# Mixture of experts: centroids in the shared expert's padding, its group made two chunks ahead, affinities turned in blocks and bounced through DRAM

## The chip, the core and the metric

The kernel runs on one core of a Trainium2 chip. A core has five engines with instruction streams of their own: TensorE (PE, matrix products out of SBUF into PSUM), VectorE (DVE), ScalarE (ACT), GpSimd (POOL) and SyncE (SP, which here only issues DMAs). They meet through semaphores. The metric is the device time of one execution in microseconds; lower is better.

## What is computed

Two layers over x of 128 sequences of 64 tokens with 128 features, 8192 tokens. Layer 0 is cross attention (16 heads) and then a mixture of 64 experts with a shared one; layer 1 is an attention by correlation and a product with ternary weights. The change is in layer 0's experts and their routing:

```python
def _L0_ffn_ref(x, centroids, expert_biases, Ws_up, Ws_down, W_up, W_down):   # x is normalised before
    shared = jax.nn.silu(xf @ Ws_up) @ Ws_down                                # hidden size 64
    aff = xf @ centroids.T                                                    # 64 affinities a token
    biased = aff + expert_biases
    _, idx = jax.lax.top_k(biased, TOP_K)                                     # 8 of 64
    w = jax.nn.sigmoid(jnp.take_along_axis(aff, idx, axis=1))
    w = w / (jnp.sum(w, axis=-1, keepdims=True) + 1e-08)
    cw = jnp.zeros((T, E), dtype=x.dtype).at[jnp.arange(T)[:, None], idx].add(w)
    h = jax.nn.silu(jnp.einsum('td,edf->etf', xf, W_up))
    y = jnp.einsum('etf,efd->etd', h, W_down)
    routed = jnp.einsum('etd,te->td', y, cw)
    return shared + routed
```

## The kernel before

The tokens are taken in 16 chunks of 512 (4 tiles of 128). Every expert is computed for every token and weighted by its gate, which is zero for those not chosen. `experts` (line 1065) walks 16 x 17 = 272 steps written out one after the other; step n does group i = n mod 17 of its chunk. Groups 0 to 15 hold four experts each, as two pairs of 128 rows; group 16 (`FULL`) is the shared expert alone, whose hidden size of 64 is filled up to 128 rows by loading `Ws_up` twice (line 247), so that the lower half can carry the correction of its hidden values.

Numbers are split into a high and a low part (`xh`, `xl`, `wuh`, `wul`, `mh`, `ml`), and a product is the sum of three products of the reduced type. In a step TensorE issues the up products of group i (`up`, lines 1384 to 1386, six of 512 columns, three for the shared group) and the down products of the group three steps earlier (`down`, lines 1400 to 1404, six; the shared group's are lines 1394 and 1395, two). In step 2 the order is turned round. ScalarE takes SiLU in place (line 1349; the shared group's is line 1347) and, one step later, casts the gated product to its high part (line 1357; shared group 1355). VectorE multiplies by the gates (line 1272) and makes the low part (line 1283; shared group 1281), which GpSimd does for groups 4, 5, 7, 10 and 14 (line 1172). Three PSUM buffers (`pu`) and three each of `m`, `mh` and `ml` go round. Down products add up in `py`, which VectorE turns in blocks in step 2 of the next chunk (`y_turn`, line 1239); the first down product of that chunk, in step 3, waits for it (`y_out`).

Between these steps, in places given by hand with the group's number, each engine does the routing of the next chunk, c + 1 (class `Routing`): the token rows come back from DRAM (`load_rows`, SP, group 13), ScalarE casts them (`high_part`, line 903, group 0), GpSimd makes the low part (`low_part`, line 910, group 1), TensorE makes the affinities (`affinities`, line 916, four fp32 products in group 1, token-major, into `e_pt`), ScalarE copies them and takes tanh (`affinities_out`, lines 921 and 922, group 2), GpSimd adds the biases (`bias`, line 937), VectorE picks the top eight and ScalarE and GpSimd work out the gates, which go to DRAM (`store`, line 1049, ScalarE's queue) and come back spread over 64 partitions (`spread_gates`, line 1038, two DMAs a group, issued by SP as soon as the buffer of four groups earlier is free). GpSimd normalises chunk c + 3 in step 12 (`ChunkNorm.norm`), VectorE turns it in blocks (`turn_rows`, line 854), SP stores it (`store_rows`, line 863). The sums go the same way (`store_sums`, `load_sums`, lines 879 and 885).

All engines run their streams in order, SP's too: `at_least` and `wait_apart` put a semaphore wait ahead of the next instruction, and whatever stands behind it on that engine waits as well.

## Time and profile before

| | us |
|---|---|
| median of 3 runs (lowest, highest) | 1216.21 (1215.54, 1216.51) |
| the profiled execution | 1213.49 |
| its span, first to last instruction | 1211.7 |
| its experts' loop, about | 284 to 1032 |

The span lies inside the profiled execution's own time, 1.8 us shorter. Rows below are of that execution. A row of a timeline has the start, the duration, the engine, the line, the operation, the output tile and its inputs with their shape, and in brackets the idle time of the engine before it with what ended it. A duration of a matmul is longer than the distance to the next one, because they overlap: the distance of two starts is what a product costs. An "x2" is two instructions drawn together. "SPq" and "ACTq" are the DMAs that these engines issue.

### The profile page before, as it was taken

The page shows a single profiled execution, that of the slowest core. Times are in us where ns is not written, and L with a number is a line of the kernel's source. Part 1 is how long each engine was busy: PE and PEld are TensorE (multiplying, and loading weights), DVE is VectorE, ACT ScalarE, POOL GpSimd, SP SyncE. Part 2 cuts the span into 40 slices and gives each one's busy share as a digit, 9 for nine tenths or more (in the row PEclk, how much of TensorE's full clock was granted, in tenths as well). Part 3 has the DMA queues.
Part 4 walks back from the last instruction along what each step waited for, and adds up shares of the span by engine and source line. Part 5 has one row for each costly group of instructions (what it writes and reads, how often), then busy time and mean ns, then how long its engine had stood idle before and what let it go on. Part 6 is the DMA issues. An engine that isn't in the chain of part 4 may idle for free. (4 is left out here: it accounts for less than half of the span.)

```text
span 1211.7 us, 28530 instructions
## 1 busy us (share of the span) xinstructions
PE 1185.2 (98%) x9747; PEld 973.4 (80%) x9747; DVE 1086.3 (90%) x2087; ACT 914.6 (75%) x1599; POOL 741.8 (61%) x801
## 2 busy tenths in 40 slices
PE   8999999999999999999999999999999999999987
PEld 6887887777888888888888888888888887799976
DVE  7999999997889989999999989989898897789996
ACT  6899998887777777777776776777777777777762
POOL 5667677865554755755746746656555523477783
PEclk9999999999999999999999999999999999999999
DMA  7411111107797898897898888988878877110004
GB/s 167 98 33 30 34 31 32 33 16 182 185 225 195 200 223 193 197 230 191 191 231 193 208 215 196 216 200 201 217 194 200 208 189 164 43 33 28 23 1 140
DMA packets 115896, 175.27 MB, mean 145 GB/s; under 512 B 21824, under 2 KB 79240, under 8 KB 115784
## 3 DMA queue, kind: packets, MB, share of 16 engines
q1 hardware_dynamic: 106992, 169.60, 58.1%
q10 hardware_dynamic: 8792, 4.26, 1.2%
q8 instruction: 60, 0.98, 0.4%
q14 instruction: 52, 0.43, 0.1%
HBM read 159.92 MB, written 13.89 MB: 143 GB/s over the span
## 5 line engine op out<-in xcount | busy, mean ns | idle before, releaser
L1172 POOL TENSOR_TENSOR e_ml<-e_m,e_mh 128x1024 fp32r<-128x1024 f32 x80 | 192.2, 2410 | 148.4 <-ACT e_mh L1357 148.4
L1349 ACT ACTIVATE shared<-shared 128x1024 f32<-128x1024 f32 x171 | 172.9, 1011 | 128.3 <-PE shared L1386 127.0
L1357 ACT CAST e_mh<-e_m 128x1024 fp32r<-128x1024 f32 x256 | 267.3, 1044 | 0.7 <-DVE e_m L1272 0.7
L1272 DVE TENSOR_TENSOR e_m<-shared,raw 128x1024 f32<-128x1024 f32 x171 | 207.9, 1216 | 36.8 <-ACT shared L1349 32.7
L1283 DVE TENSOR_TENSOR e_ml<-e_m,e_mh 128x1024 fp32r<-128x1024 f32 x176 | 225.5, 1281 | 10.5 <-ACT e_mh L1357 10.5
L1400 PE MATMUL e_py<-e_mh,wdh 128*128 128x512 f32 x512 | 203.2, 397 | 0.0
L1401 PE MATMUL e_py<-e_mh,wdl 128*128 128x512 f32 x512 | 201.8, 394 | 0.0
L1404 PE MATMUL e_py<-e_ml,wdh 128*128 128x512 f32 x512 | 161.2, 396 | 0.9 <-DVE e_ml L1283 0.8
L1384 PE MATMUL shared<-r_xh,wuh 128*128 128x512 f32 x349 | 138.2, 396 | 0.1
L1386 PE MATMUL shared<-r_xl,wuh 128*128 128x512 f32 x349 | 138.1, 396 | 0.0
L1385 PE MATMUL shared<-r_xh,wul 128*128 128x512 f32 x349 | 138.0, 395 | 0.0
L1349 ACT ACTIVATE e_pu<-e_pu 128x1024 f32<-128x1024 f32 x85 | 86.0, 1012 | 62.6 <-PE e_pu L1386 62.6
L1272 DVE TENSOR_TENSOR e_m<-e_pu,raw 128x1024 f32<-128x1024 f32 x85 | 103.3, 1215 | 15.0 <-ACT e_pu L1349 13.5
L1404 PEld LDWEIGHTS e_py<-e_ml,wdh 128*128 128x128 f32 x512 | 96.1, 188 | 24.9 <-DVE e_ml L1283 1.3
L1400 PEld LDWEIGHTS e_py<-e_mh,wdh 128*128 128x128 f32 x512 | 96.3, 188 | 23.9
L1401 PEld LDWEIGHTS e_py<-e_mh,wdl 128*128 128x128 f32 x512 | 96.3, 188 | 22.5
L662 PEld LDWEIGHTS pob<-vx,pT 128*64 128x64 f32 x2048 | 66.1, 138 | 28.1 <-issue 26.9
L277 DVE TENSOR_REDUCE mx<-shared 128x16 f32<-128x1024 f32 x64 | 76.8, 1200 | 2.9 <-PE shared L606 2.4
L1384 PEld LDWEIGHTS shared<-r_xh,wuh 128*128 128x128 f32 x349 | 65.6, 188 | 16.2 <-DVE e_m L1272 0.6
L1386 PEld LDWEIGHTS shared<-r_xl,wuh 128*128 128x128 f32 x349 | 65.6, 188 | 15.9
L1385 PEld LDWEIGHTS shared<-r_xh,wul 128*128 128x128 f32 x349 | 65.6, 188 | 15.7
L282 DVE TENSOR_TENSOR prob<-shared,mx 128x1024 f32<-128x1024 f32 x64 | 77.7, 1214 | 0.3 <-issue 0.2
(260 smaller groups left out, 2791.2 us busy)
## 6 DMA issues: line engine op xcount, KB each, us to landing
raw<-gates_scratch SPq DMA_DIRECT2D x512, 256.0 KB, 5.3
x_res<-in_x_dram SPq DMA_DIRECT2D x64, 64.0 KB, 1.8
xcT<-in_ctxT_dram SPq DMA_DIRECT2D x64, 64.0 KB, 2.0
held<-in_ctx_dram SPq DMA_DIRECT2D x32, 128.0 KB, 2.1
y_scratch<-held SPq DMA_DIRECT2D x60, 64.0 KB
raw<-y_scratch SPq DMA_DIRECT2D x15, 256.0 KB, 7.1
x_scratch<-r_xc SPq DMA_DIRECT2D x56, 64.0 KB
raw<-x_scratch SPq DMA_DIRECT2D x14, 256.0 KB, 7.5
```

Source lines behind the costliest of these rows:

```text
L282: nc.vector.tensor_tensor(prob[:, r % 2].rearrange("p (g h) k -> p g h k", h=4), ps, by_group(mx[:, r % 2, :]).unsqueeze(3).to_broadcast([ ...
L1172: nc.gpsimd.tensor_tensor(flat(ml[k][:]), flat(m[k][:]), flat(mh[k][:]).bitcast(F32), ALU.subtract).then_inc(m_low[1], 1)
L1272: nc.vector.tensor_tensor(flat(m[r % 3][:]), flat(pu[r % 3]), flat(gt[i % SPREAD]), ALU.mult).then_inc(gated, 1)
L1283: nc.vector.tensor_tensor(flat(ml[k][:]), flat(m[k][:]), flat(mh[k][:]).bitcast(F32), ALU.subtract).then_inc(m_low[0], 1)
L1349: nc.scalar.activation(flat(pu[k]), flat(pu[k]), ACT.Silu).then_inc(silued, 1)
L1357: nc.scalar.copy(flat(mh[k][:]), flat(m[k][:])).then_inc(m_high, 1)
L1384: nc.tensor.matmul(pu[k][:, j, :], cst["wuh"][:, w], xh[:, b, :], start=True, stop=False)
L1385: nc.tensor.matmul(pu[k][:, j, :], cst["wul"][:, w], xh[:, b, :], start=False, stop=False)
L1386: ins = nc.tensor.matmul(pu[k][:, j, :], cst["wuh"][:, w], xl[:, b, :], start=False, stop=True)
L1400: nc.tensor.matmul(py[:], cst["wdh"][:, w], mh[k][:, j, :], start=(i == 0 and j == 0), stop=False)
L1401: nc.tensor.matmul(py[:], cst["wdl"][:, w], mh[k][:, j, :], start=False, stop=False)
L1404: ins = nc.tensor.matmul(py[:], cst["wdh"][:, w], ml[k][:, j, :], start=False, stop=False)
```

## The change

- The lower half of the shared group's padding is loaded with the transposed centroids, an input of its own, in place of the second `Ws_up`. The three up products of the shared group then give the shared hidden values in rows 0 to 63 and the affinities, expert-major, in rows 64 to 127.
- The shared group of step 16 of chunk c works on the tokens of chunk c + 2 (none in the last two chunks). Its hidden values stay in one of three `hidden` buffers until chunk c + 2's down products. Chunks 0 and 1 get theirs by `extra` in steps 5 and 8 of chunk 0. ScalarE takes the shared SiLU twice, once for each half of the partitions.
- VectorE turns the affinities in 32 x 32 blocks out of PSUM (`turn_affinities`, step 16), ScalarE's queue stores them (`store_affinities`), SP loads them token-major in step 4 of its order (`load_affinities`); ScalarE's tanh and GpSimd's bias addition of step 2 read what was loaded. TensorE's affinity products and ScalarE's copy remain for chunk 1 only.
- For that the tokens of chunk c + 2 are needed a chunk earlier: `load_rows` moves from SP's group 13 to 9 (chunk 0: 15 to 11), `high_part` from group 0 to group 10 of the chunk before (chunk 0: 12), `low_part` from group 1 to group 12. In chunk 0 `turn_rows` moves from step 5 to 4, `store_rows` from groups 10 to 13 to groups 7 and 8.
- The centred rows (`xc`) move into a free part of `held`, the turned sums into `held`'s next part. Semaphores that were never used in this loop go.

```diff
-                    13: [(raw[:, 0, E // 2 * P + k * FH:E // 2 * P + (k + 1) * FH], dram["Ws_up"]) for k in range(2)] +
+                    13: [(raw[:, 0, E // 2 * P + k * FH:E // 2 * P + (k + 1) * FH], dram[name])
+                         for k, name in enumerate(("Ws_up", "centT"))] +
...
+        self.affT = self.uv.rearrange("p u j e -> p (u j e)")[E:]
+        self.aff_blocks = self.aff.rearrange("p j e -> p (j e)")
+        self.aff_scratch = nc.dram_tensor("affinities_scratch", (E, 512), F32, kind="Internal").ap()
...
+    def turn_affinities(self, dve, p_aff, c):
+        at_least(dve, self.a_stored, 16 * (c - 2))
+        self.nc.vector.transpose(self.affT, p_aff).then_inc(self.a_turned, 1)
+    def store_affinities(self, eng, c):
+        at_least(eng, self.a_turned, c - 1)
+        eng.dma_start(self.aff_scratch, self.affT).then_inc(self.a_stored, 16)
+    def load_affinities(self, sp, c):
+        at_least(sp, self.a_stored, 16 * (c - 1))
+        at_least(sp, self.biased_done, c)
+        at_least(sp, self.aff_out, c)
+        for h in range(2):
+            place = self.aff_scratch[32 * h:32 * h + 32].rearrange("k (j r) -> j k r", j=4)
+            sp.dma_start(self.aff_blocks[:, h * P:(h + 1) * P], place).then_inc(self.a_loaded, 16)
+    def tanh_of(self, act, c):
+        at_least(act, self.a_loaded, 32 * (c - 1))
+        self.nc.scalar.activation(self.natural(self.th), self.by_halves(), ACT.Tanh, scale=0.125).then_inc(self.aff_out, 1)
+    def bias_loaded(self, pool, c):
+        at_least(pool, self.a_loaded, 32 * (c - 1))
+        eb = self.cst["eb"][:].unsqueeze(1).to_broadcast([P, 4, E])
+        self.nc.gpsimd.tensor_tensor(self.natural(self.biased), self.by_halves(), self.natural(eb), ALU.add).then_inc(self.biased_done, 1)
...
+                        if i == 1 and first:
+                            routing.low_part(pool, 1, 1)
+                        if i == 2 and first:
+                            routing.bias(pool, 1)
+                        if i == 2 and not first:
+                            routing.bias_loaded(pool, c + 1)
...
+                    if i == 12 and exists(c + 2) and not first:
+                        routing.low_part(pool, c + 2, (r // GROUPS + 2) % 3)
                     if i == 12 and exists(c + 3):
                         norm(c + 3)
+                    if i == 12 and first:
+                        routing.low_part(pool, 2, 2)
...
+                    if i == 4 and c > 0 and exists(c + 1):
+                        routing.load_affinities(sp, c + 1)
-                    if i == (15 if c == 0 else 13) and exists(c + 2):
+                    if i == (11 if c == 0 else 9) and exists(c + 2):
                         routing.load_rows(sp, c + 2)
...
+                    if live(n, 0, turns) and i == FULL and ahead(chunk(0)):
+                        at_least(dve, up_done, nth(n))
+                        routing.turn_affinities(dve, pu[r % 3][E:, 0, :], chunk(0) + 2)
+                    if first_of(n) and i in (8, 11):
+                        c = 0 if i == 8 else 1
+                        at_least(dve, extra_high, c + 1)
+                        again = hidden[c][FH:, :]
+                        nc.vector.tensor_tensor(again, yT[FH:, :], again.bitcast(F32), ALU.subtract).then_inc(extra_low, 1)
...
-                            nc.scalar.activation(m[k][:, 0, :], pu[k][:, 0, :], ACT.Silu).then_inc(silued, 1)
+                                nc.scalar.activation(m[k][0:FH, 0, :], pu[k][0:FH, 0, :], ACT.Silu)
+                                nc.scalar.activation(m[k][FH:, 0, :], pu[k][0:FH, 0, :], ACT.Silu).then_inc(silued, 1)
...
-                            nc.scalar.copy(mh[k][:, 0, :], m[k][:, 0, :]).then_inc(m_high, 1)
+                            nc.scalar.copy(hidden[(chunk(1) + 2) % 3], m[k][:, 0, :]).then_inc(m_high, 1)
...
-                    if i == 0 and not first:
-                        routing.high_part(act, c + 1, (r // GROUPS + 1) % 3)
-                    if i == (3 if first else 2):
-                        routing.affinities_out(act, pt_aff, c + 1)
+                    if i == FULL and exists(c + 2):
+                        routing.store_affinities(act, c + 2)
+                    if i == (12 if first else 10) and exists(c + 2):
+                        routing.high_part(act, c + 2, (r // GROUPS + 2) % 3)
+                    if first and i == 3:
+                        routing.affinities_out(act, pt_aff, 1)
+                    if not first and i == 2:
+                        routing.tanh_of(act, c + 1)
...
+                def extra(c):
+                    at_least(pe, routing.x_low, c + 1)
+                    at_least(pe, routing.aff_out, 2)
+                    at_least(pe, extra_silued, c)
+                    w = slice(2 * FULL * P, 2 * FULL * P + FH)
+                    nc.tensor.matmul(p_extra[0:FH, :], cst["wuh"][:, w], xh[:, c, :], start=True, stop=False)
+                    nc.tensor.matmul(p_extra[0:FH, :], cst["wul"][:, w], xh[:, c, :], start=False, stop=False)
+                    nc.tensor.matmul(p_extra[0:FH, :], cst["wuh"][:, w], xl[:, c, :], start=False, stop=True).then_inc(extra_up, 1)
...
+                        nc.tensor.matmul(py[:], cst["wdh"][:, pairs[0][1]], hidden[c % 3], start=False, stop=False)
+                        nc.tensor.matmul(py[:], cst["wdl"][:, pairs[0][1]], hidden[c % 3], start=False, stop=True).then_inc(down_done, 1)
...
+                            if (r - RING) % GROUPS == FULL and ahead(chunk(RING)):
+                                at_least(pe, routing.a_turned, chunk(RING) + 1)
+                        if i == FULL and ahead(chunk(0)):
+                            at_least(pe, routing.x_low, chunk(0) + 3)
+                            up(n, i, r % 3, (r // GROUPS + 2) % 3)
...
-                    if i == (3 if first else 1) and exists(c + 1):
-                        routing.affinities(pe, pt_aff, c + 1)
+                    if first and i == 3:
+                        routing.affinities(pe, pt_aff, 1)
+                    if first and i in (5, 8):
+                        extra((i - 5) // 3)
```

## Rows read from the trace of the kernel before

**Rows 1.** The page's part 1: busy us of each engine, share of the span, instructions.

```profile
PE 1185.2 (98%) x9747; PEld 973.4 (80%) x9747; DVE 1086.3 (90%) x2087; ACT 914.6 (75%) x1599; POOL 741.8 (61%) x801
```

**Rows 2.** Busy us by chunk: length, PE, PEld, DVE, ACT, POOL, clock, DMA.

```profile
514.08:560.93 46.85, 46.85 (x206) 37.93 (x205) 42.98 (x66) 34.67 (x41) 28.49 (x21) 1.00 0.87 210
...
sum 562.30, PE 562.30 PEld 455.25 DVE 515.59 ACT 416.30 POOL 338.16; mean PE 46.86 PEld 37.94 DVE 42.97 ACT 34.69 POOL 28.18
```

**Rows 3.** TensorE's timeline over the start of the chunk at 514.08.

```profile
514.08 0.39 PE L1384 MATMUL shared<-r_xh,wuh 128*128 128x512 f32 x1
...
516.88 0.39 PE L1384 MATMUL e_pu<-r_xh,wuh 128*128 128x512 f32 x1
...
519.68 1.00 PE L916 MATMUL e_pt<-centT,raw 128*128 128x64 f32 x8
520.49 0.48 PE L1394 MATMUL e_py<-e_mh,wdh 128*128 128x512 f32 x1
520.80 0.39 PE L1395 MATMUL e_py<-e_mh,wdl 128*128 128x512 f32 x1
...
523.83 0.40 PE L1400 MATMUL e_py<-e_mh,wdh 128*128 128x512 f32 x1
...
535.96 0.63 PE L1404 MATMUL e_py<-e_ml,wdh 128*128 128x512 f32 x2
```

**Rows 4.** All instructions on the tile e_pt: duration min/median/max in ns, first and last.

```profile
L916 PE MATMUL e_pt<-centT,raw x120: 218/275/275, 290.1 to 942.1; 128*128 128x64 f32 x120
```

**Rows 5.** VectorE's timeline, first chunk (two rows) and the loop's end (one).

```profile
299.17 0.70 DVE L854 STREAM_TRANSPOSE r_xc<-r_xn 128x512 f32<-128x512 f32 x1
...
304.80 1.22 DVE L1272 TENSOR_TENSOR e_m<-e_pu,raw 128x1024 f32<-128x1024 f32 x1
...
1031.12 0.69 DVE L1281 TENSOR_TENSOR e_mh<-e_m,e_mh 64x512 fp32r<-64x512 f32 x1
```

**Rows 6.** VectorE's timeline over the start of the chunk at 514.08.

```profile
512.96 0.86 DVE L1253 BATCH_NORM_STATS2 e_y_st<-x_res 128x6 f32<-128x128 f32 x4
514.44 1.87 DVE L1283 TENSOR_TENSOR e_ml<-e_m,e_mh 128x1024 fp32r<-128x1024 f32 x1 [0.62 <-ACT e_mh L1357]
...
518.34 1.56 DVE L1281 TENSOR_TENSOR e_mh<-e_m,e_mh 64x512 fp32r<-64x512 f32 x1
...
522.20 0.71 DVE L1239 STREAM_TRANSPOSE held<-e_py 128x512 f32<-128x512 f32 x1
```

**Rows 7.** GpSimd's timeline over the same stretch.

```profile
512.81 2.42 POOL L1172 TENSOR_TENSOR e_ml<-e_m,e_mh 128x1024 fp32r<-128x1024 f32 x1 [2.49 <-ACT e_mh L1357]
...
518.04 1.30 POOL L910 TENSOR_TENSOR r_xl<-raw,r_xh 128x512 fp32r<-128x512 f32 x1
...
532.18 4.78 POOL L1172 TENSOR_TENSOR e_ml<-e_m,e_mh 128x1024 fp32r<-128x1024 f32 x2 [0.36 <-ACT e_mh L1357]
```

**Rows 8.** ScalarE's timeline over the same stretch.

```profile
512.88 0.60 ACT L1347 ACTIVATE e_m<-shared 128x512 f32<-128x512 f32 x1
513.37 1.04 ACT L1357 CAST e_mh<-e_m 128x1024 fp32r<-128x1024 f32 x1
...
524.49 0.38 ACT L921 COPY raw<-e_pt 128x256 f32<-128x256 f32 x1
524.75 0.40 ACT L922 ACTIVATE raw<-e_pt 128x256 f32<-128x256 f32 x1
```

**Rows 9.** DMAs issued at 556.4, at 560.8 and at 541 to 546.5: KB, median us to landing.

```profile
raw<-gates_scratch SPq DMA_DIRECT2D x2, 256.0 KB, 4.1
...
raw<-gates_scratch SPq DMA_DIRECT2D x1, 256.0 KB, 7.6
...
raw<-x_scratch SPq DMA_DIRECT2D x1, 256.0 KB, 8.5
```

**Rows 10.** DMA issues by ScalarE and SP at the end of that chunk, in their timelines.

```profile
553.51 0.59 ACTq L1049 DMA_DIRECT2D gates_scratch<-raw  x1
...
556.45 1.08 SPq L1038 DMA_DIRECT2D raw<-gates_scratch  x2
```

More of the change, by code:

```diff
@@ L835, in __init__ @@
         self.spread = [sem(f"r_spread{k}") for k in range(self.SPREAD)]
-        self.idle = {e: sem(f"r_idle_{e}") for e in ("dve", "act", "pool", "sp", "pe")}
+        self.idle = dict.fromkeys(("dve", "act", "pool", "sp", "pe"))
     def turn_in(self, pe, pt, c):
@@ L1108, in experts @@
         y_rooted = sem("e_y_rooted")
-        idle = {e: sem(f"e_idle_{e}") for e in ("dve", "act", "pool", "sp", "pe")}
+        idle = dict.fromkeys(("dve", "act", "pool", "sp", "pe"))
         low_by_pool = (4, 5, 7, 10, 14)
@@ L1115, in flat, with ahead, nth @@
             return t.rearrange("p a t -> p (a t)")
+        def ahead(c):
+            return c + 2 < chunks
+        def nth(n):
+            return n + 1 - (1 if n > (chunks - 2) * GROUPS + FULL else 0)
         def await_low(eng, i, c):
+            if i == FULL and not ahead(c):
+                return
             for q, groups in zip(m_low, (low_by_dve, low_by_pool)):
                 if i in groups:
-                    at_least(eng, q, c * len(groups) + groups.index(i) + 1)
+                    at_least(eng, q, c * len(groups) + groups.index(i) + 1 - (1 if groups == low_by_dve and c == chunks - 1 else 0))
         def await_gated(eng, i, c):
             if i == FULL:
-                at_least(eng, silued, c * GROUPS + GROUPS)
+                if ahead(c):
+                    at_least(eng, silued, nth(c * GROUPS + FULL))
             else:
@@ L1169, in step @@
                         k = (r - 1) % 3
-                        after(m_high, n)
+                        after(m_high, nth(n - 1))
                         after(down_done, n - 3)
@@ L1321, in step @@
                             y_aggregate(c - 1)
-                    if first and i == 5:
+                    if first and i == 4:
                         routing.turn_rows(dve, 2)
```

85 lines of the change are left out of this document (57 added, 28 removed).

## The prediction

> **What bounds the kernel now.** First the page: TensorE is busy 98% of the span and VectorE 90% [rows 1]. A busy TensorE may still be a stalled one, because its matmuls overlap, so the next view is the stage table: in the chunk that starts at 514.08 us TensorE has no idle time, VectorE 42.98 us of 46.85, ScalarE 34.67, GpSimd 28.49, at the full clock; the mean of twelve such chunks is the same, 46.86 [rows 2]. Then TensorE's own timeline: from the start of group 0 to that of group 1, twelve products of 512 columns, is 516.88 - 514.08 = 2.80 us, so one product per 0.2333 us [rows 3]. A chunk has 16 groups of twelve such products and one group of five, 197 in all, which is 45.97 us. The chunk lasts 46.85, and the missing 0.88 us stands in one place: the eight affinity products start at 519.68, the next one at 520.49, and the one after it 0.31 us later instead of 0.23. That is 0.81 + 0.08 = 0.89 us [rows 3]. So the experts' loop is paced by the issue of TensorE's products, and the affinities are the only part of a chunk that isn't a full 512-column product. In the text below S is the start of a chunk's group 0 on TensorE (514.08 in the rows).
>
> **TensorE: what goes.** The affinity products come 120 times, 8 for each of 15 chunks [rows 4]. The change keeps chunk 1's and drops those of chunks 2 to 15: 14 x 0.89 = 12.5 us off. The affinities are now rows 64 to 127 of the shared expert's three up products, which were issued anyway with a second copy of Ws_up in those columns: nothing added.
>
> **TensorE: what is moved.** Chunks 0 and 1 need their shared group made apart: 6 products in chunk 0, 6 x 0.2333 = +1.4 us. Chunks 14 and 15 have none to make ahead: 2 x 3 products off, -0.7 us each. Chunk 14's counts in full. Chunk 15's falls into the drain, where GpSimd's and VectorE's last corrections set the end, so I don't count it as such. What I count there is the shared group's correction, 0.69 us at 1031.12, which stood between VectorE's last ordinary correction and its first normalisation for the next stage [rows 5] and is gone. Between 0 and 0.7, I take 0.4. Together +1.4 - 0.7 - 0.4 = +0.3.
>
> **VectorE: +1 transpose a chunk.** The nearest row is the transpose of py out of PSUM, 0.71 us for as many columns; half of that if 64 partitions cost half [rows 6]. I take 0.7. It stands after the statistics that end at about 513.8 and ahead of group 15's correction, where VectorE now sits idle 0.62 us and then needs 1.87 us, part of it spent waiting: GpSimd's correction of group 14 runs beside it until 515.23 [rows 6, 7]. On ScalarE the shared SiLU becomes two of 64 partitions, 0.60 us each by the one of before (or 0.30), so group 15's cast ends 0.6 later, near 515.0 [rows 8]. VectorE's correction then starts there instead of at 514.44, waits for GpSimd until 515.23 as before, and ends some 0.1 us later at most. The transpose lies in idle time. Next, the shared group's own correction took 1.56 us at 518.34, with GpSimd's low part running at 518.04 beside it, against 0.69 in the drain [rows 5, 6, 7]. The low part leaves this place for group 12, so up to 0.87 us come back here. I take 0.4, because VectorE then waits for the next SiLU. What it costs if the cover is gone: the transpose of py ends at 522.91 and TensorE's first down product, which needs it, starts at 523.83, or 522.94 once the affinities are gone [rows 3, 6]. The margin is 0.03 us without the 0.4, 0.43 with it.
>
> **GpSimd.** The low part (1.30 us) goes to group 12, ahead of the normalisation. GpSimd has 2.49 us idle before group 14's correction [rows 7], which holds it. The bias addition now waits for the loaded affinities; queued behind it are the denominator and group 4's correction.
>
> **ScalarE.** One copy of 0.38 us goes, at a spacing of 0.26 [rows 8]; one SiLU comes. Queued behind its wait for the transposed affinities (about S+0.4) is the next chunk's first SiLU, which needs products that end at S+1.4: covered. The cast of the tokens moves to group 10 of the chunk before, and its load to SP's group 9. SP gets there when group 5 is gated, five groups or 14.0 us ahead of that cast; less two issues, 12.8 us remain, and such a load took 8.5 [rows 3, 9].
>
> **The bounce, the only new latency.** The transpose ends at about 512.96 + 0.86 + 0.7, S+0.4; the issue on ScalarE's queue ends at S+1.0. How fast a store is visible is shown by the gates' store: its second half is issued at 553.51 for 0.59 us, and SP, which waits for it, goes on at 556.45, 2.35 us after that [rows 10]. So the loads are issued from S+3.4 on, the second half a microsecond later. SP holds back group 4's gates meanwhile: they are issued about S+4.5 and land after 4.1 to 7.6 us [rows 9], by S+12.6, and are wanted five groups into the chunk, past S+14. No row shows a load of this shape. Its ends are those of the spread gates, 4.1 us and 7.6 us with four groups queued [rows 9]: S+8.0 to S+11.5; as it is a quarter of their size but queued behind them, I take S+9. ScalarE's tanh would start where the copy stands now, 524.49 - 0.89 or S+9.5 [rows 8]. If it starts later, everything behind it on ScalarE shifts, up to group 4's cast and with it GpSimd's correction that waits for it (532.18, two in 4.78 us, so 2.39 each, the first ending at 534.57), which TensorE wants at 535.96: 1.39 us, and 0.26 more from the copy that is gone [rows 3, 7, 8]. So TensorE stalls only when the loads land after S+11.2. I cost the bounce at 0; at the far end of 7.6 us it is 0.3 x 14 = 4 us.
>
> By the Trainium skill, DMA: Bandwidth & Descriptors, section "Why a DMA increments its semaphore by 16 and not by 1", a transfer is split over the largest number of engines, up to 16, that divides the slowest dimension on both sides. The load's are 4 and 128, so it would run on 4 engines, and as an estimate from that page its 64 KB would last as long as 256 KB on 16: no longer S+9 but the far end, S+11.5, and 4 us less gained, 1208 us for 1204.0. No row here shows how many engines a transfer uses.
>
> **The first chunk.** The rows of chunk 2 are now stored at groups 7 and 8 of SP's order, ahead of group 8's gates, and their transpose (299.17 before) moves about 1.2 us up. The stores then end near 299.6 and gates 8 follow; with 4.1 us they land at about 304.3, and are wanted at 304.80 + 0.7 for the three extra products [rows 5, 9]. Cost 0; at 7.6 us it is 2.3 us, once.
>
> **Sum.** -12.5 + 0.3 = -12.2 us, against the profiled execution's own 1213.49 us: 1201.3. That execution is 2.7 us below the median of the runs, 1216.21, so I carry the difference over: 1204.0 us.
>
> **The rivals.** (1) Late loads, faster by less: a landing at S+11.5 to S+12.0 stalls TensorE 0.3 to 0.8 us in each of 14 chunks and gives 1208 to 1215. For it: the queue is full at this point. Against it: only 128 KB are behind that queue, whose last transfer, issued by S+0.5, is in by about S+8.
> (2) Late loads, slower: the same place, from the point where the stall is dearer than 0.89 us, a landing after S+12.1. A pair that takes the 8.5 us of the tokens' load [rows 9] from a store seen 1 us later than the gates' one lands at S+13.4: 2.2 x 14 = 31 us, less 12.2, 1235 us.
> (3) VectorE becomes the bound at the chunk's edge: if the transpose isn't hidden, py is freed up to 0.7 us late, less 0.03: 14 x 0.7 = 9.8 us given back, 1214 us; with half of it, 1209. For it: VectorE has only 3.9 us spare a chunk [rows 2]. Against it: the 0.62 us and the 0.87 us named above.
> (4) It doesn't do what it says: TensorE's 0.89 us turn into a wait for something else in the same place (the shared group's tokens, the turned affinities' buffer): 1216.
>
> **How the numbers follow.** Forecast 0.70, its own range 1202 to 1206; rival 1 0.11; rival 2 0.07; rival 3 0.08; rival 4 0.04. The likeliest is 1204.0. Low end: the drain in full and the runs' own spread of half a microsecond, 1202. High end: the forecast with the first chunk's 2.3 us and 0.3 us a chunk of rival 1 or 3, 1210; this leaves out the worse half of rivals 1 and 3 and all of 2 and 4, just under 0.2. A change under 0.2% (2.4 us) can't be told from none here. Faster by more: 0.70 + most of rivals 1 and 3 = 0.87; within: 0.06; slower: 0.07.
>
> **What would show it.** Right: chunks of 45.96 us, no affinity products but chunk 1's, TensorE without idle time between the chunks, the group after them starting 0.2333 us on. Rival 1 or 2: ScalarE's tanh waits for a DMA past S+11 and TensorE's ml products of group 4 wait for GpSimd. Rival 3: the first down product of a chunk waits for VectorE's transpose of py. The shared correction near 0.7 us instead of 1.56 shows the moved low part right. Wrong altogether: chunks at 46.8 us or more.

## The result, and the profile after

The changed kernel is slower: 1243.59 us, median of 4 runs (1240.76 to 1245.62), against 1215.88 for the kernel before (1215.41 to 1216.51); ratio 1.0226, 95% interval 1.0205 to 1.0247. The forecast was 1204.0. The profiled execution took 1243.17 us, with a span of 1241.4.

The page of the changed kernel, first part; it answers to [rows 1]:

```profile
span 1241.4 us, 28405 instructions
PE 1193.0 (96%) x9635; PEld 955.3 (77%) x9635; DVE 1068.5 (86%) x2101; ACT 928.0 (75%) x1601; POOL 721.6 (58%) x801
```

TensorE has 112 instructions fewer (14 x 8 affinity products), and its share falls, as VectorE's and GpSimd's do: they wait. The stage table of the changed kernel says where; its columns are those of [rows 2]. The first line is one chunk, the second is chunks 2 to 13:

```profile
721.60:771.70 50.10, 47.30 (x199) 36.44 (x197) 41.53 (x68) 35.62 (x41) 27.08 (x21) 1.00 0.80 195
...
380.30:968.20 587.90, 566.82 (x2366) 437.74 (x2365) 497.56 (x797) 426.52 (x481) 317.98 (x236) 1.00 0.82 201
```

Twelve chunks take 587.90 us, 48.99 each, where each took 46.85. From chunk 1's start to chunk 14's, 331.8 to 968.2, 27.3 us are lost; chunk 0 is 1.4 us longer, as forecast; chunk 14 is 0.8 shorter, where the forecast had 0.89 + 0.7 = 1.6; what follows chunk 15's start takes 227.2 us, 0.3 less. (Another 2.1 us go in the first stage, which the change doesn't touch; in the traces of this case chunk 0 starts anywhere from 283.2 to 287.8 us.) TensorE's timeline of the changed kernel, where the affinities stood in [rows 3]:

```profile
724.56 0.63 PE L1513 MATMUL e_py<-e_ml,wdh 128*128 128x512 f32 x2
725.03 0.39 PE L1502 MATMUL e_py<-e_hidden,wdh 128*128 128x512 f32 x1
725.26 0.40 PE L1503 MATMUL e_py<-e_hidden,wdl 128*128 128x512 f32 x1
```

Two products in 0.47 us and the next at once: the 0.89 us are gone, as said. The list of waits of the changed kernel (engine, tile and line, what it waited for: sum in us, times, longest) shows what came in their place:

```profile
POOL raw L962 <- DMA raw<-affinities_scratch: 116.1, 14, 11.5
...
ACT e_mh L1437 <- DVE e_m L1350: 63.6, 72, 2.3
DVE e_m L1350 <- DMA raw<-gates_scratch: 53.1, 60, 2.1
...
ACT raw L957 <- DMA raw<-affinities_scratch: 46.8, 14, 4.5
```

Two of them are DMAs that come late on the path: VectorE's multiplication waits for the gates 60 times (2 times and 1.0 us before), ScalarE's tanh waits in each of 14 chunks. (GpSimd's wait, the longest, stood at 82.1 us for the tanh in the kernel before, and e16_all4 below keeps 95.8 us of it at no cost.) One such place in the timelines of SP, ScalarE and VectorE (S, the start of group 0 on TensorE, is 719.40):

```profile
717.35 5.98 SPq L1078 DMA_DIRECT2D raw<-gates_scratch  x8
728.03 1.15 SPq L947 DMA_DIRECT2D raw<-affinities_scratch  x2
729.23 1.13 SPq L1078 DMA_DIRECT2D raw<-gates_scratch  x2
...
721.05 0.50 ACTq L938 DMA_DIRECT2D affinities_scratch<-raw  x1
...
732.97 0.42 ACT L957 ACTIVATE raw<-raw 128x256 f32<-128x256 f32 x1 [3.93 <-DMA raw<-affinities_scratch]
...
734.33 1.23 DVE L1350 TENSOR_TENSOR e_m<-shared,raw 128x1024 f32<-128x1024 f32 x1 [3.28 <-ACT shared L1429]
```

The store is issued at 721.05, S+1.65 (about S+0.5 in the forecast), and SP goes on only at 728.03, 6.98 us later; after the gates' store it took 2.94 [rows 10]. Group 4's gates leave at 729.23, S+9.8 (S+4.5 in the forecast), and the slower of the two lands 5.4 us after its issue, at S+15.7 (S+12.6); the tanh starts at S+13.6 (S+9.5). The line of the store, over all 14:

```profile
L938 ACTq DMA_DIRECT2D affinities_scratch<-raw x14: 493/499/520, 330.7 to 967.6; - x14
...
DMA to landing us min/median/max: 5.3/6.3/7.4
```

### The profile page after: what moved, and what is told of

Its sections match the earlier page's. It is cut to its first block and busy times, and to the rows that moved or that the text cites. A ratio compares the mean times of both kernels' runs of the same rounds, so it can differ in the third digit from the quotient of the medians.

```text
span 1241.4 us, 28405 instructions
## 1 busy us (share of the span) xinstructions
PE 1193.0 (96%) x9635; PEld 955.3 (77%) x9635; DVE 1068.5 (86%) x2101; ACT 928.0 (75%) x1601; POOL 721.6 (58%) x801
## 5 line engine op out<-in xcount | busy, mean ns | idle before, releaser
L1513 PE MATMUL e_py<-e_ml,wdh 128*128 128x512 f32 x512 | 166.1, 405 | 16.3 <-DVE e_ml L1361 11.4
L1513 PEld LDWEIGHTS e_py<-e_ml,wdh 128*128 128x128 f32 x512 | 90.9, 188 | 57.0 <-DVE e_ml L1361 24.6
L1429 ACT ACTIVATE e_pu<-e_pu 128x1024 f32<-128x1024 f32 x85 | 85.6, 1007 | 27.8 <-PE e_pu L1480 23.8
L283 DVE TENSOR_TENSOR prob<-shared,mx 128x1024 f32<-128x1024 f32 x64 | 77.7, 1214 | 0.3 <-issue 0.2
L962 POOL TENSOR_TENSOR raw<-raw,eb 128x256 f32<-128x256 f32 x14 | 10.3, 739 | 116.1 <-DMA raw<-affinities_scratch 116.1
```

Source lines behind the costliest of these rows:

```text
L283: nc.vector.tensor_tensor(prob[:, r % 2].rearrange("p (g h) k -> p g h k", h=4), ps, by_group(mx[:, r % 2, :]).unsqueeze(3).to_broadcast([ ...
L1429: nc.scalar.activation(flat(pu[k]), flat(pu[k]), ACT.Silu).then_inc(silued, 1)
L1513: ins = nc.tensor.matmul(py[:], cst["wdh"][:, w], ml[k][:, j, :], start=False, stop=False)
```

## The experiments

### The order on SP and the place of the tanh

First theory A: the store comes late because eight gate transfers are in the DMA engines ahead of it; that holds SP, and with it the gates of group 4 on, and the tanh. Rivals: B, the engines can't carry the changed chunk in any order; C, only the late tanh matters. Times within a chunk are counted from here on, in the expectations too, from T, the start of the chunk's first SiLU, 2.2 us after S (721.60 above). The diffs are against the changed kernel where nothing else is said.

```diff
-        at_least(sp, self.a_stored, 16 * (c - 1))
+        older = c if c == 2 else c - 1                      # e1_stale
+        at_least(sp, self.a_stored, 16 * (older - 1))
...
-                    if i == 4 and c > 0 and exists(c + 1):  # e2_behind5
-                        routing.load_affinities(sp, c + 1)
                     routing.spread_gates(sp, (r // GROUPS) % 3, i)
+                    if i == 5 and c > 0 and exists(c + 1):
+                        routing.load_affinities(sp, c + 1)
...
-                    late = 1 if first else 0                # e3_late1, on each engine; e4_both: this and e2_behind5
+                    late = 1
```

> What is changed: the scratch has three slots and SP loads the affinities that were stored one chunk earlier, so from chunk 3 on each chunk is routed by the affinities of the chunk before it. All instructions, bytes and queue places stay; only the fresh store no longer releases the loads. Theory A (the store that becomes visible 5.3 to 7.4 us after issue holds SP in front of group 4's gates, and ScalarE's tanh behind the loads): both waits go; the waits of e_m on gates_scratch fall from 53 us to under 10, those of tanh from 47 us to under 5, and the time is 1204 to 1209 us. Theory B (the engines or the DMA queues can't carry the changed chunk, whatever the order): 1235 to 1245 us. Theory C (only the tanh's wait matters): also 1204 to 1209; the next two kernels part A from C.

> What is changed: SP waits for the store and issues the two affinity loads behind the gates of group 5, and no longer ahead of those of group 4. Theory A: group 4's and 5's gates leave SP at once, so the waits of e_m on gates_scratch fall from 53 us to under 15; the tanh is released as late as in the changed kernel or up to 0.5 us later, which keeps 1 to 2.5 us a chunk: 1220 to 1238 us. Theory B: 1235 to 1245. Theory C (the gates' waits are only the echo of the late tanh): no gain, 1240 to 1250 us.

> What is changed: the chain from the tanh on (tanh, squares, fourth powers, bias added to what was loaded, denominators, gates turned, gates stored) stands one group later in every chunk, as it does in chunk 0 already; the loads keep their place on SP. Theory A: the tanh has 3.1 us more, so its wait falls from 47 us to under 15, but the gates of groups 4 to 11 stay late: 1222 to 1238 us. Theory C (the tanh alone): 1204 to 1210 us. Theory B: 1235 to 1245.

> What is changed: both of the former two, the loads behind group 5's gates and the chain from the tanh on one group later. Theory A: neither the gates nor the tanh come late; 1204 to 1210 us, 6 to 12 us under the kernel before. Theory B: 1235 to 1245. Theory C: no faster than with the later chain alone.

Measured, against a kernel before of 1215.88: e1_stale 1245.01 us, e2_behind5 1263.72, e3_late1 1271.65, e4_both 1262.34. All miss what A expected. B's range holds for the first alone, at its upper end; the other three are slower than any of the theories said. In e1_stale SP isn't held (from chunk 2 on the first load leaves by T+2.5, not at T+4.2 to T+6.9), and yet the tanh starts as late, at T+10.2 or after, and the gates wait as long:

```profile
DVE e_m L1352 <- DMA raw<-gates_scratch: 56.5, 66, 2.1
...
ACT raw L958 <- DMA raw<-affinities_scratch: 46.0, 14, 4.1
```

The loads end when the engines get to them, whenever they are issued. In e2_behind5 the gates are on time (0.5 us of waits) but the loads come still later (69.8 us of tanh waits); in e3_late1 the tanh's wait falls, if only to 20.8 us, but gates stored a group later come late (94.0 us); e4_both has 75.6 us of tanh waits and 7.4 for the gates. So a late tanh can cost as much as late gates: e2_behind5 loses 48 us with its gates on time. Whoever goes first delays the other, which looks like work that is queued for, and not like an order that was missed.

### Fewer bytes, an earlier start, no bounce

```diff
-                    routing.spread_gates(sp, (r // GROUPS) % 3, i)
+                    routing.spread_gates(sp, (r // GROUPS) % 3, i, 16 if c > 0 and i < 4 else FH)   # e5_quiet
...
-                        if i == 9 + late:                   # e6_early; the other slots of the tail likewise
+                        if i == (10 if first else 8):
                             routing.weights(pool, nc.gpsimd, "pool", c + 1)
...
-        at_least(act, self.a_loaded, 32 * (c - 1))          # e7_nobounce, e8_traffic
-        self.nc.scalar.activation(self.natural(self.th), self.by_halves(), ACT.Tanh, scale=0.125)
+        self.nc.scalar.activation(self.natural(self.th), self.natural(self.aff), ACT.Tanh, scale=0.125)
```

> What is changed: from chunk 1 on, the gates of groups 0 to 3 are spread to 16 of 64 partitions in each half (the other 48 keep what an earlier group left there), so the eight transfers that stand ahead of the bounce carry a quarter of their bytes. Nothing else moves. Theory D (the 8 gate transfers, 2 MB, keep all 16 DMA engines full until about 9 us after the chunk's start, and the bounce's store and loads, whenever issued, end with them; the tanh is late by that, the next gates are stored late by that, and so the next 2 MB start late): the store lands in under 4.5 us instead of 5.3 to 7.4, the loads by 7 us into the chunk, the tanh starts at its slot of about 8 to 9.5 us instead of 10.2 to 11.9; time 1203 to 1210 us. Theory F (the bounce is slow by itself: small rows, two trips through memory): store still over 5 us, tanh at 10 or later, 1232 to 1245 us.

> What is changed: from chunk 1 on, the tail of the gate chain (reciprocals, weights, sums, gates, their turn, their store) stands one group earlier; the tanh, squares and fourth powers keep their place. Theory D: the gates are stored 2.9 us earlier, so the 2 MB start and end about 2.9 us earlier against the next chunk's start; the loads land by 8 us, the tanh finds them, the loop closes the other way; waits of e_m on gates_scratch under 15 us, tanh waits under 15 us, time 1204 to 1214 us, under the kernel before. Theory G (the bounce's bytes and small rows are more than the DMA engines can carry beside the gates): still over 1230 us. Theory F: tanh still at 10 us or later, 1225 us or more.

> What is changed: the bounce is left out, neither store nor loads; the tanh and the bias of every chunk from 2 on read the affinities of chunk 1, which stay in SBUF, so the routing of chunks 2 to 15 is that of chunk 1. The fold into the shared group, the turning on VectorE, the moved row loads and every slot stay. Theories D, F and G: all of the loss is in the bounce, 1202 to 1208 us. Theory H (another part of the change costs too: the row loads two groups after one another, the new order on POOL and ACT): 1212 us or more.

> What is changed: the bounce runs in full, store, SP's wait for it and both loads, but lands in a tile aside; the tanh and the bias read the affinities of chunk 1 as in the kernel without a bounce, and so never wait for it (the squares wait for the store, long done). Theory D: with the tanh on time the gates are stored on time and the 2 MB are through early, so SP's wait is short; 1203 to 1212 us. Theory A (SP's wait in front of group 4's gates is a loss by itself): waits of e_m on gates_scratch over 30 us, 1215 to 1235 us. Theory G: 1225 us or more.

Measured, against 1216.45: e5_quiet 1201.62, with chunks of 45.96 us and the store landing in 2.3 us; the bounce isn't slow by itself, F falls. That is close to D's 1203 to 1210; but with fewer gate rows every DMA engine has less to do, so this run doesn't tell D's loop from a plain shortage of engines. e6_early 1242.69, far from D's 1204 to 1214, but it is no test of D's loop: the gates' store is issued 11.3 us ahead of the next chunk's T on average (9.0 in the changed kernel), and group 0's gates still leave SP no earlier (4.2 us ahead of that T, 4.1 in the changed kernel): they follow the store's second issue by 6.6 us, and no longer by 4.4. The earlier start never came about. e7_nobounce 1210.14, between the 1202 to 1208 of D, F and G and the 1212 or more of H; e8_traffic 1239.48: with nobody waiting for its data the bounce still costs 29 us, and the tanh's wait 4 us on top of that (the changed kernel takes 1243.59). As the whole explanation C falls. e7_nobounce also keeps 38.9 us of waits for gates, where the kernel before had 1.0 us, though no byte more is moved: its chunks, 46.55 us on average, are only shorter. (The profiled execution is the slowest of its four, 1207.63 to 1213.62.)

### Standing still, or traffic

```diff
+        older = c if c == 2 else c - 1                      # e9_nohold: on e8_traffic
+        at_least(sp, self.a_stored, 16 * (older - 1))
...
-                    if not first and i == 2:                # e10_behind4; loads behind i == 4
+                    if not first and i == 4:
                         routing.tanh_of(act, c + 1)
...
-        self.aff_scratch = nc.dram_tensor("affinities_scratch", (E, 512), F32, kind="Internal").ap()
+        self.aff_scratch = nc.dram_tensor("affinities_scratch", (2, 4, 32, P), F32, kind="Internal").ap()   # e12_wide, e13_wideonly
...
-            place = self.aff_scratch[32 * h:32 * h + 32].rearrange("k (j r) -> j k r", j=4)
-            sp.dma_start(self.aff_blocks[:, h * P:(h + 1) * P], place).then_inc(self.a_loaded, 16)
+            sp.dma_start(self.aff_blocks[:, h * P:(h + 1) * P],
+                         self.aff_scratch[h].rearrange("j k r -> (j k) r")).then_inc(self.a_loaded, 16)
```

> What is changed: as in the run whose bounce lands aside (tanh and bias read chunk 1's affinities and wait for no DMA), but SP's loads read the affinities stored a chunk earlier, from three slots, so SP does not stand in front of group 4's gates either. Store and loads still move their bytes. Theory A2 (of the 29 us between the kernel without a bounce and the one whose bounce lands aside, SP's standing still is the cause: DMA engines idle, then a backlog that never clears): 1208 to 1216 us, waits of e_m on gates_scratch at most 45 us. Theory I (the loads' 256 rows of 512 B run on few DMA engines, and the gates behind them land with the slowest): 1225 us or more, those waits over 60 us.

> What is changed: the whole change, computed in full, with the loads behind group 4's gates on SP instead of ahead of them, and the start of the routing chain closed up from chunk 1 on: tanh and bias at group 4 (was 2), squares 5, fourth powers and denominators 6, top 5, marks 6 and 7, the first two reciprocals at 7; from the last reciprocals on every slot stays. So SP's wait stands in front of nothing that is due before about 5.5 us into the chunk, and the tanh has 5.3 us more. Theory A2: tanh waits under 10 us, gates' waits at most 45 us, 1206 to 1218 us. Theory I: the gates' waits stay over 60 us, 1225 us or more.

> What is changed: as the kernel with the loads behind group 4's gates and the chain closed up, and the affinities' scratch laid out so that each load reads one block of 128 rows for 128 partitions (slowest dimension 128 on both sides, was 4); the store becomes two of 256 rows of 512 B in all. Theory I: the loads spread over all DMA engines, no ring falls behind: 1204 to 1212 us, and 10 us or more under the kernel without the new layout. Theory A2: no difference from it by more than 3 us.

> What is changed: the changed kernel with only the new layout of the affinities' scratch (each load 128 rows for 128 partitions); the loads stay ahead of group 4's gates, tanh and chain in their old slots. Theory I: the loads land 2 to 3 us earlier, gates' waits under 35 us: 1208 to 1225 us. Theory A2: SP still stands still until the store lands: 1235 us or more.

Measured, against 1214.78: e9_nohold 1233.94, e10_behind4 1232.41, e12_wide 1221.81 (10 runs, 1216.46 to 1224.80), e13_wideonly 1243.03. Traffic alone, without SP's wait and without the tanh's, costs 23.8 us over e7_nobounce, with 84.2 us of waits for the gates; A2 falls. The same bytes laid out for more engines give 10.6 us back (e10_behind4 to e12_wide), which is for theory I, though 1221.81 lies above the 1204 to 1212 that it expected. e13_wideonly is a plain miss of I: there the tanh starts earlier, at T+8.3 to T+10.8, and the time stays; SP still holds the gates back, 76.4 us of waits.

### Four DMA engines

How many engines a transfer uses can be read after all. First from the semaphores: in the trace of the kernel before, the DMAs write the semaphore of the tokens' stores 280 times for 56 stores, 5 times each, and that of the sums' stores 300 times for 60; for each spreading of gates and each load of tokens' rows or sums it is 16 times. Of the five writes of an affinity load in the changed kernel one comes 1.0 us after the issue and four from 2.5 us on. The affinities' store has 16; stores and loads in the new layouts all have 16. The gates' stores share a semaphore with one earlier transfer, 166 writes for 31, which fits 5 and 16 as well. Second from a stretch in which nothing but small rows is under way. The DMA view of the kernel before, from 571.9 to 573.1 us (the busy share of the 16 engines in 40 slices, in tenths; then rows and share):

```profile
DMA  0040012122232322333222232222223223222322
...
DMA packets 169, 0.09 MB, mean 72 GB/s; under 512 B 8, under 2 KB 168, under 8 KB 169
...
q1 hardware_dynamic: 169, 0.09, 25.8%
```

168 small rows are queued back to back, and the share stays near a quarter: 0.258 x 16 = 4.1 engines. In the stage table of the kernel before, the 10 us around a chunk's start show the other kind, the gates' 4 KB rows, on all of them:

```profile
560.00:570.00 10.00, 10.00 (x49) 8.24 (x48) 9.07 (x15) 5.79 (x8) 4.74 (x5) 1.00 0.99 229
```

By the Trainium skill, DMA: Bandwidth & Descriptors, section "Rules for kernel authors", an outermost dimension of fewer than 16 confines a whole transfer to at most so many engines; the section "Why a DMA increments its semaphore by 16 and not by 1" adds that they are the lowest-numbered ones. The 25.8% and the five writes agree with the first. That it is always the same four no row shows by number, but the DMA records speak for it: from 400 to 900 us in the kernel before, at least one 512 B row is under way for 115 us, and more than five of them are for 6.1 us of that, never more than eight, although such transfers are issued in pairs; in e15_allwide, where all but the gates' stores are laid out anew, more than five are under way in 87 of 185 us, up to 24. Transfers on different fours would have run beside one another.

In the kernel before, ten transfers a chunk have a slowest dimension of 4: four stores of token rows, four of sums, two of gates, 10 x 128 rows of 512 B. Counted in the trace's DMA records from 400 to 900 us, a 4 KB row takes 271 ns on average, a 512 B row 29, a 2 KB row 152. One of the four then works, per chunk, 128 x 0.271 (gates) + 320 x 0.0294 (small rows) + 16 x 0.152 (two wide loads) = 34.7 + 9.4 + 2.4 = 46.5 us of 46.85. The other twelve work 37.1. The bounce adds 64 x 0.0294 + 4 x 0.14 = 2.5 us to each of the four. (The expectation of e14_rows puts the gates at 36.5 us and the sum at 47.8; counted, it is 34.7 and 46.5.) These sums are estimates, and half a microsecond in them means little: up to 22 rows are under way at once on 16 engines, so records overlap, and a 4 KB row takes 263 to 281 ns on average from kernel to kernel. This is theory J, and these are its tests:

```diff
-            place = self.x_scratch[32 * b:32 * b + 32].rearrange("i (a r) -> a i r", a=4)     # e14_rows; y_scratch likewise
-            sp.dma_start(place, self.x_turned[:, b * P:(b + 1) * P]).then_inc(self.x_stored, 16)
+            sp.dma_start(self.x_scratch[b], self.x_turned[:, b * P:(b + 1) * P]).then_inc(self.x_stored, 16)
...
-        sp.dma_start(self.xs.rearrange("p a r -> p (a r)"), self.x_scratch).then_inc(self.x_loaded, 16)
+        for b in range(4):
+            sp.dma_start(self.xs[32 * b:32 * b + 32], self.x_scratch[b].rearrange("(a i) r -> i a r", a=4)).then_inc(self.x_loaded, 16)
...
+                        for h in range(2):                                                     # e17_bnarrow, on the kernel before
+                            sp.dma_start(routing.aside[:, h * P:(h + 1) * P], entry.ctx[4 * c:4 * c + 4, 32 * h:32 * h + 32]).then_inc(routing.eps_preset, 16)
...
+                            sp.dma_start(routing.aside[:, h * P:(h + 1) * P], entry.ctx[4 * c + h]).then_inc(routing.eps_preset, 16)   # e18_bwide
```

> What is changed: the changed kernel, computed in full, its bounce and all its slots as they are; only the older bounces of the tokens' rows and of the sums are laid out anew in memory, so that each of their eight 64 KB stores a chunk writes one block of 128 rows from 128 partitions (its slowest dimension was 4), and each load becomes four of 32 partitions. Theory J (transfers whose slowest dimension is 4 run on four DMA engines only, always the same; these four carry 4 KB gate rows like the others and the small rows besides, by rows of the trace before 36.5 us of gates + 320 rows x 0.029 us + 2 us = 47.8 us of a chunk's 46.85, so they were full before the change, and the bounce's 64 rows a chunk on each made the loss): waits of e_m on gates_scratch fall from 53 us to under 15; 1203 to 1214 us. Theory G (all DMA engines are full, whatever the split): no gain beyond 5 us, 1238 us or more; six more issues on SP may make it worse.

> What is changed: computed in full; all three bounces (tokens' rows, sums, affinities) in the layout whose slowest dimension is 128 or 32, the affinities' loads behind group 4's gates and the start of the routing chain closed up. Theory J: 1202 to 1208 us, gates' waits under 5 us, no tanh waits, chunks of 45.96 us. Theory G: no better than 1216 us, what the kernel with a wide affinities' bounce alone and the same slots gave at its best.

> The kernel before, with nothing of the change, plus two loads of 64 KB a chunk (chunks 1 to 14) that land in a tile nobody reads, issued by SP ahead of group 4's gates with no wait for a store; each has 4 x 32 rows of 512 B, slowest dimension 4. Theory J: the four engines get 64 more rows each, 1.9 us a chunk: gates' waits rise from 1 us to over 40, 1230 to 1245 us. Theory G or a cause in the change's own slots: 1214 to 1222 us.

> The kernel before with the same two extra loads a chunk, same bytes and same 512 B rows, but 128 rows for 128 partitions (slowest dimension 128). Theory J: 16 rows an engine, half a microsecond a chunk: 1215 to 1224 us, and 12 us or more under the other. Theory G: the same time as the other within 3 us.

Measured, against 1216.68: e14_rows 1218.97 (10 runs, 1214.51 to 1221.20), e16_all4 1204.31 (1203.18 to 1205.21), e17_bnarrow 1236.94, e18_bwide 1218.99. Two loads that nobody waits for, added to the kernel before, cost 20 us when they are narrow and about 2 us when they are wide (interval of the ratio 0.9997 to 1.0035), with the same bytes and rows. Their waits for the gates, and TensorE's for VectorE behind them, e17_bnarrow first:

```profile
DVE e_m L1278 <- DMA raw<-gates_scratch: 76.0, 85, 2.4
...
PE e_py L1410 <- DVE e_ml L1289: 14.2, 18, 1.2
```

```profile
DVE e_m L1278 <- DMA raw<-gates_scratch: 48.3, 56, 2.1
...
PE e_py L1410 <- DVE e_ml L1289: 0.8, 1, 0.8
```

The wide loads too make VectorE wait for gates, but that hardly reaches TensorE. G, for which both had to cost the same, falls.

e14_rows relieves the four and leaves the bounce as it is. The gates are on time, as J expected; the time misses its 1203 to 1214, because J left out the tanh, which is what is left:

```profile
ACT raw L958 <- DMA raw<-affinities_scratch: 30.2, 14, 3.0
...
DVE e_m L1351 <- DMA raw<-gates_scratch: 2.2, 4, 0.9
```

e16_all4 has both cured, within J's 1202 to 1208. Its page, and two of its chunks in the stage table:

```profile
span 1202.9 us, 28506 instructions
PE 1177.2 (98%) x9635; PEld 963.9 (80%) x9635; DVE 1079.8 (90%) x2101; ACT 924.8 (77%) x1601; POOL 727.4 (60%) x801
```

```profile
560.97:606.93 45.96, 45.96 (x198) 37.03 (x197) 42.85 (x68) 35.32 (x41) 26.97 (x20) 1.00 0.91 213
652.90:698.86 45.96, 45.96 (x198) 37.03 (x197) 42.35 (x68) 35.27 (x40) 27.87 (x20) 1.00 0.92 210
```

In these two chunks TensorE is without idle time, 45.96 us each; ratio to the kernel before 0.9897, interval 0.9875 to 0.9919. The mean share of the DMA engines is now 0.92, above the 0.82 of the slow kernel.

The sum for one of the four engines, beside the mean chunk of the profiled execution from chunk 1's start to chunk 14's (TensorE's own bound is 46.85 us in the kernels on before, 45.96 in the others; a profiled execution lies up to 5.1 us from its kernel's median, 0.4 us a chunk):

| kernel | the four work, us | chunk, us |
|---|---|---|
| before | 46.5 | 46.85 |
| after | 46.5 + 2.5 = 49.0 | 48.95 |
| e7_nobounce | 46.5 | 46.55 |
| e9_nohold | 49.0 | 48.48 |
| e10_behind4 | 49.0 | 48.12 |
| e12_wide | 46.5 + 32 x 0.0294 = 47.4 | 47.07 |
| e17_bnarrow | 46.5 + 64 x 0.0294 = 48.4 | 48.75 |
| e18_bwide | 46.5 + 16 x 0.0294 = 47.0 | 47.02 |
| e5_quiet | 49.0 - 24 x 0.271 = 42.5 | 45.97 |
| e16_all4, e15_allwide | 34.7 + 224 x 0.0294 = 41.3 | 45.99, 46.05 |
| e19_brows | 34.7 + 192 x 0.0294 = 40.3 | 46.85 |
| e14_rows | 34.7 + 256 x 0.0294 + 0.6 = 42.8 | 46.77 |
| e1_stale, e6_early, e8_traffic | 49.0 | 49.02, 48.69, 48.43 |
| e13_wideonly | 47.4 | 48.89 |
| e2_behind5, e3_late1, e4_both | 49.0 | 50.07, 50.96, 49.92 |

Down to e19_brows the chunk follows the sum within 0.9 us where the sum lies above TensorE's bound, and is TensorE's where it lies below. In the rest SP's wait or the late tanh can come on top: up to 2.0 us a chunk over the sum in e3_late1, 1.5 in e13_wideonly, and 0.8 over TensorE's bound in e14_rows.

### What is left

e15_allwide has the three layouts of e16_all4 and every slot of the changed kernel; e19_brows has on the kernel before the new layouts of the tokens' rows and of the sums, whose part is

```diff
-            place = self.y_scratch[32 * a:32 * a + 32].rearrange("k (b r) -> b k r", b=4)
-            sp.dma_start(place, yT[:, a * P:(a + 1) * P]).then_inc(self.y_stored, 16)
+            sp.dma_start(self.y_scratch[a], yT[:, a * P:(a + 1) * P]).then_inc(self.y_stored, 16)
...
+        for a in range(4):
+            sp.dma_start(self.y_rows[32 * a:32 * a + 32].rearrange("k (b r) -> k b r", b=4),
+                         self.y_scratch[a].rearrange("(b k) r -> k b r", b=4)).then_inc(self.y_loaded, 16)
```

> What is changed: the changed kernel in full, with all three bounces in the wide layout but every slot as the change has it (affinities' loads ahead of group 4's gates, tanh at group 2). Theory J with the prediction's own account of the bounce: the gates are on time (waits under 10 us); the store is seen about 5 us after its issue, the wide loads land near 8.5 us into the chunk, 1 us past the tanh's slot of 7.9, which the prediction's slack of 1.65 us covers: 1203 to 1208 us. Theory K (the late tanh still costs when the gates are on time, as it seems to in the kernel with the older bounces laid out anew): 1209 to 1217 us, so that closing up the chain was needed.

> The kernel before with nothing of the change but the tokens' and the sums' bounces in the wide layout. If the kernel before was paced by TensorE's products alone, with the four DMA engines just short of the end: 1213 to 1219 us, chunks of 46.85 us, no difference from before. If those engines already paced it: 1200 to 1210 us, and the gain of the kernel with all three bounces laid out anew would be theirs and not the fold's.

Measured, against 1216.26: e15_allwide 1208.85 (8 runs, 1203.63 to 1212.35), ratio 0.994, interval 0.992 to 0.996; e19_brows 1216.28, ratio 1.0004, interval 0.9994 to 1.0014. So the layout gives the kernel before nothing, and the gain of e16_all4 is the fold's, which the layout lets through. (Its closed-up slots were not tried on the kernel before, whose chunk is TensorE's.) With the old slots the median lies at the edge of what J and K expected. In the one execution profiled, of 1201.9 us span, the tanh starts at T+7.9 to T+9.5, and neither it nor the gates wait long:

```profile
DVE e_m L1353 <- DMA raw<-gates_scratch: 16.3, 24, 2.4
...
ACT raw L960 <- DMA raw<-affinities_scratch: 12.8, 12, 1.6
```

No profile of its slower executions was taken; what they lose stays open.

## Why the prediction was wrong

- **TensorE, what goes: right.** The 14 x 0.89 us are gone from TensorE, and e16_all4 gives the chunk of 45.96 us and, at 1204.31, the forecast time. The extra products of chunk 0 cost 1.4 us, as worked out; chunk 14 is 0.7 shorter in e16_all4 (45.26).
- **VectorE and GpSimd: right, once the gates are on time.** The transpose takes 0.72 us. In e16_all4 it ends at S+0.5 (559.14 + 0.72, S at 559.37), and TensorE waits once, 0.2 us, for py's transpose. In the changed kernel, where the gates hold VectorE up, it ends at S+1.6, and rival 3's sign does show: 11 waits for py's transpose, 3.6 us in all (0.52 at 728.96). They come behind the late gates and are small beside the 27.3 us. The shared correction takes 0.69 us now that the low part has left its side; I had counted on 0.4 of the 0.87.
- **"The bounce, the only new latency ... I cost the bounce at 0": the step that failed.** It treated the bounce as a delay in one chain and asked only when its data arrive. It also misjudged the delay: the store is seen 5.3 to 7.4 us after its issue, where I took 2.35 from the end of it; its issue, in 13 of 14 chunks, is about 1.1 us later than I had it; the tanh, which waits for the loads, starts 12.4 to 14.1 us after S, where I had them land at S+9 and had slack to S+11.2, and in e1_stale it is as late with loads that leave 4 us earlier; group 4's gates land at S+14.1 to S+16.1, where I had S+12.6. But the price was elsewhere: 64 small rows, and 4 of 2 KB, more on DMA engines that already worked some 46.5 of 46.85 us. No term of the sum stood for that. The slack itself was sized well: in e14_rows, with gates on time, the tanh starts at S+11.0 to S+12.6 and the chunk is 0.8 us over TensorE's, as in rival 1's 0.3 to 0.8 for S+11.5 to S+12.0.
- **"No row here shows how many engines a transfer uses": wrong.** The count of semaphore writes does, and so does the stretch of small rows at 25.8%. I used the rule of the Trainium skill for the landing of these two loads alone, S+11.5 and 4 us. Its larger consequence was in the ten older transfers of the same shape; and a DMA share of 0.86 over the chunks hides four engines that are nearly full among twelve at 37.1 / 46.85 = 0.79.
- **Rival 2 named 1235 us, near the result by luck.** It had TensorE stall on the late tanh, and its signs are there: the tanh starts past S+11 in every chunk, and TensorE waits 4.9 us for GpSimd's low parts (e_ml). But with the tanh's wait taken away 1239.48 us remain (e8_traffic). The runs split the loss by taking its parts away one after another: 6.1 us from the predicted 1204.0 to e7_nobounce, where by the sum the four engines are the next bound as soon as TensorE is faster (no run has that kernel with the new layouts); 23.8 for the traffic (e9_nohold); 5.5 for SP's wait in front of the gates (e8_traffic); and 4.1 for the tanh (the changed kernel). Such steps add up whatever their cause (medians of three series, whose kernels before lie within 1.7 us), and their sizes depend on the order: with the four relieved, SP's wait leaves VectorE 2.2 us of waits for the gates (e14_rows). The late tanh is the main loss in e2_behind5 and e4_both, where the loads were put later, and in e14_rows.
- **The first chunk at 0: right**, 45.90 us against 44.51 + 1.4.

## What to carry to other kernels

Cost a new transfer by the work it puts on the engines it runs on, not by its bytes or its arrival: count rows by the slowest dimension of each transfer, add up the engines that narrow ones share, and hold that against the stage's length. A mean DMA share well under 1 says nothing about the fullest engine; look for a stretch that has small rows alone and see at which share it stands, or count how often a transfer writes its semaphore (here 16 times, or 5 on four engines). And when a kernel is sped up, ask which resource was only just behind the old bound: here, by the sum, 0.35 us a chunk.

## What the hardware showed that I had not expected

- A store from ScalarE's queue, which has nothing else in it at that time, takes 5.3 to 7.4 us behind eight transfers of SP's queue and 2.3 us behind a quarter of their bytes (e5_quiet). A queue of its own was no way past. Its rows themselves are late: the first runs 2.8 to 4.5 us after the issue (1.1 to 1.4 in e5_quiet), and the last of the semaphore's writes comes 0.6 to 1.0 us after the end of the last row. By the Trainium skill, DMA: Bandwidth & Descriptors, section "Queues, rings and completion order", an increment lands only after every earlier write of that DMA engine, across its queues. By the numbers above that can be at most the smaller part of the delay here.
- Small rows are not slow here: 512 B in 29 ns and 4 KB in 271 are 17 and 15 GB/s for one engine. What was dear was that four engines carried all 1280 of them a chunk, beside their share of the 4 KB rows.
